# Fused layer kernel: the first stage's outputs normalised and gated bank by bank, one table for ln and exp, and a new order of work on all engines

**Profiler page.** How to read it: one execution, slowest core, us unless ns; L and a number is a source line. 1 busy time by engine, 2 the same in 40 slices (tenths; PEclk the granted TensorE clock), 3 DMA queues, 4 the chain that set the end, 5 groups by cost and what they waited for, 6 DMA issues and landing times. The chain is left out here.

```text
span 3041.2 us, 62526 instructions
## 1 busy us (share of the span) xinstructions
PE 2866.5 (94%) x22877; PEld 1805.0 (59%) x22878; DVE 2282.8 (75%) x4028; ACT 1867.4 (61%) x3491; POOL 689.7 (23%) x964
## 2 busy tenths in 40 slices
PE   5999999986999999999999999998978999999997
PEld 4777777774333333333333333336767888888886
DVE  5777776774999999999999999976876555555553
ACT  3666666662888888888888888885533222222221
POOL 2222222222000000000000000001102555555554
PEclk7899998986999999999999999998889999999999
DMA  1223322224222222222222222216742333333332
GB/s 46 84 98 112 110 99 98 103 79 131 60 74 72 87 67 67 66 73 72 67 63 71 72 70 67 64 44 189 238 137 73 51 52 50 50 52 50 50 52 37
DMA packets 170749, 243.11 MB, mean 80 GB/s; under 512 B 30920, under 2 KB 118240, under 8 KB 170512
## 3 DMA queue, kind: packets, MB, share of 16 engines
q1 hardware_dynamic: 121920, 170.57, 18.0%
q0 software_dynamic: 31152, 52.33, 8.7%
q10 hardware_dynamic: 17440, 16.98, 1.7%
HBM read 126.53 MB, written 111.21 MB: 78 GB/s over the span
## 5 line engine op out<-in xcount | busy, mean ns | idle before, releaser
L1030 DVE TENSOR_REDUCE b_mxq<-b_p_m 128x1 f32<-128x1024 f32 x1024 | 1220.8, 1221 | 76.3 <-PE b_p_m L1057 67.1
L964 ACT ACTIVATE b_probs<-b_p_e 128x512 f32<-128x512 f32 x2048 | 1105.8, 597 | 140.4 <-PE b_p_e L1110 36.6
L1057 PE MATMUL b_p_m<-b_kst,b_qst 64*128 64x512 f32 x1536 | 568.2, 449 | 0.8 <-DVE b_mxq L1030 0.8
L1110 PE MATMUL b_p_e<-b_qst,b_kst 64*128 64x512 f32 x1536 | 559.9, 444 | 0.2 <-ACT b_probs L964 0.2
L1082 PE MATMUL b_p_o<-b_probs,b_vst 128*32 128x256 f32 x6160 | 481.9, 390 | 0.5 <-ACT b_probs L964 0.4
L1110 PEld LDWEIGHTS b_p_e<-b_qst,b_kst 64*128 64x128 f32 x1536 | 236.4, 184 | 312.5 <-ACT b_probs L964 266.1
L1851 ACT COPY d_hT<-d_p_h 128x512 f32<-128x512 f32 x136 | 79.8, 587 | 401.4 <-PE d_p_h L1944 386.6
L1082 PEld LDWEIGHTS b_p_o<-b_probs,b_vst 128*32 128x32 f32 x6160 | 126.3, 108 | 243.6 <-issue 133.1
L1821 POOL DMA_INDIRECT out_dram<-d_y,d_to x136 | 217.7, 1601 | 199.5 <-DVE d_y L1895 97.4
L1952 PE MATMUL d_p_y<-w2T,d_hT 128*128 x1088 | 257.1, 379 | 1.5 <-ACT d_hT L1851 1.5
L1057 PEld LDWEIGHTS b_p_m<-b_kst,b_qst 64*128 64x128 f32 x1536 | 234.0, 185 | 15.8 <-DVE b_mxq L1030 12.4
(11 more groups left out here) (317 smaller groups left out, 4582.4 us busy)
## 6 DMA issues: line engine op xcount, KB each, us to landing
b_qst<-qk_d SPq DMA_DIRECT2D x288, 64.0 KB
b_kst<-qk_d SPq DMA_DIRECT2D x288, 64.0 KB
qk_d<-a_hi SPq DMA_DIRECT2D x32, 512.0 KB, 2.8
qk_d<-a_lo SPq DMA_DIRECT2D x32, 512.0 KB, 3.8
v_d<-a_v_s SPq DMA_DIRECT2D x16, 1024.0 KB, 4.6
o_d<-b_oT POOLq DMA_DIRECT2D x63, 256.0 KB, 2.7
b_vst<-v_d SPq DMA_DIRECT2D x48, 256.0 KB
raw<-in_L_ffn_w_dram SPq DMA_DIRECT2D x24, 512.0 KB, 5.1
```

The lines of the kernel that those rows point to most:

```text
L964: nc.scalar.activation(probs[(2 * step + e % 4 // 2) % BUFS][:, (e % 2) * 512:(e % 2 + 1) * 512], p_e[(slot(e) if more1 else e) % EB][:], ...
L1030: V_.reduce_max(mxq[half][:, h, qt:qt + 1], p_m[j % 2][:], AX.X).then_inc(s["m_red"], 1)
L1057: mm(p_m[j % 2][:, kh * 512:(kh + 1) * 512], qst[r][rows(h), qt * P:(qt + 1) * P], kst[r][rows(h), kh * 512:(kh + 1) * 512], start=True, s ...
L1110: mm(p_e[u % EB][:], kst[r][rows(h), kt * P:(kt + 1) * P], qst[r][rows(h), a * 512:(a + 1) * 512], start=True, stop=True).then_inc(s["e_ps ...
```

**Starting point.**

| | us |
|---|---|
| median of three runs | 3040.33 |
| profiled execution, its own time | 3042.93 |
| span of the profile | 3041.2 |
| TensorE busy | 2866.5 (94%) |
| VectorE busy | 2282.8 (75%) |
| ScalarE busy | 1867.4 (61%) |
| GpSimd busy | 689.7 (23%) |

**Computes.**

```python
x = x + _L0_attn_ref(_layernorm(x), Wq, Wk, Wv, Wg, Wgk1, Wgk2, bgk2, Wout, rms_w)
x = x + _L0_ffn_ref(_layernorm(x), ln1_w, ln2_w, wq, wk, wv, wo, gate_w, w1, w2, w3)

def _L0_attn_ref(x, ...):
    q, k, v = heads(x @ Wq), heads(x @ Wk), heads(x @ Wv)          # 4 heads, 32 keys, 64 values each
    g = jnp.maximum(jax.nn.log_sigmoid(x @ Wgk1 @ Wgk2 + bgk2) / 16.0, -3.0)
    o = _gla_scan(q, k, v, heads(g))                               # S = S * exp(g) + k v; o = q S
    o = o * jax.lax.rsqrt(jnp.mean(o * o, axis=-1, keepdims=True) + 1e-5) * rms_w
    o = o.reshape(B, N, 256) * jax.nn.silu(x @ Wg)
    return o @ Wout
# _L0_ffn_ref: rmsnorm, q/k/v projections, softmax attention with 16 heads, wo, and 8 experts of which 2 are taken
```

**Patch.** The outputs are squared, summed, rooted and gated in two parts, one for each of the two PSUM banks that hold them, and they are multiplied by the gate G straight from PSUM, which does away with ScalarE's copy of them. ScalarE loads one table that has both ln and exp ahead of the gate. The second pair of the softmax attention's values goes from between the projections q and k to behind the transposes of the keys. The roots for x1 are reordered, its normalised tiles are released one by one and transposed tile by tile, and the lists of all engines get a new order. The tile `mask` shares the memory of `o2`. The guards `if not 0 <= n < N: return` are left out below.

```diff
-    mask = sb("mask", [P, HT])
...
+    mask = o2[:].rearrange("p t d -> p (t d)")[:, 0:HT]
...
         for n in bodies:
             store_projection(n - 1, 1, "st_k")
-            store_values(n - 1)
             if n == N - 1:
                 load_first_pair()
             store_sum(n)
+            store_values(n - 1)
             store_projection(n, 0, "st_q")
...
-        def output_squares(h):
-            act.wait_ge(s["o_ps"], h + 1)
-            A.activation(o2[:].rearrange("p t d -> p (t d)"), p_g[:, 0:2].rearrange("p a c -> p (a c)"), ACT.Square, scale=DV ** -0.5).then_inc(s["o2_done"], 1)
-
-        def outputs(h):
-            A.copy(o_s[:].rearrange("p t d -> p (t d)"), p_g[:, 0:2].rearrange("p a c -> p (a c)")).then_inc(s["o_s_done"], 1)
-
-        def gate(f):
...
+        def output_squares(h, part):
+            act.wait_ge(s["o_ps"], 2 * h + part + 1)
+            A.activation(o2[:, 2 * part:2 * part + 2].rearrange("p t d -> p (t d)"), p_g[:, part], ACT.Square, scale=DV ** -0.5).then_inc(s["o2_done"], 1)
+
+        def gate_table(f):
+            A.preload_act_table_set("natural_log_exp_and_others")
...
+        def gate_absolute(f):
...
+        def gate_exponential(f):
...
+        def gate_logarithm(f):
...
-        def q_k(f):
+        def query(f):
...
+        def key(f):
...
         def decays(f):
+            act.wait_ge(s["cum_done"], f + 1)
+            A.activation(e_cum[:], cum[:], ACT.Exp)
+            A.activation(decay[:], cum[:].rearrange("p (c j) -> p c j", j=C)[:, :, C - 1], ACT.Exp).then_inc(s["exps"], 1)
             act.wait_ge(s["tail_done"], f + 1)
             A.activation(e_tail[:], tail[:], ACT.Exp).then_inc(s["exps_tail"], 1)
-            A.activation(e_out[:], rel[:], ACT.Exp, scale=-1.0)
-            A.activation(e_in[:], rel[:], ACT.Exp).then_inc(s["exps_rel"], 1)
-            A.activation(e_cum[:], cum[:], ACT.Exp)
-            A.activation(decay[:], cum[:].rearrange("p (c j) -> p c j", j=C)[:, :, C - 1], ACT.Exp).then_inc(s["exps"], 1)
+            act.wait_ge(s["rel_done"], f + 1)
+            A.activation(e_in[:], rel[:], ACT.Exp)
+            A.activation(e_out[:], rel[:], ACT.Exp, scale=-1.0).then_inc(s["exps_rel"], 1)
...
         def attention_input(h):
+            act.wait_ge(s["xrT_ps"], h + 1)
             for k in range(2):
-                act.wait_ge(s["xrT_ps"], 2 * h + (k + 1))
                 A.mul(xrT[:, k], p_g[:, 2 + k], ln1w_s[:, k:k + 1]).then_inc(s["xrT_done"], 1)
...
         for n in bodies:
+            input(n + 1)
+            output_squares(n, 0)
             rounded(n - 1, 3)
-            input(n + 1)
-            output_squares(n)
+            gate_table(n + 1)
+            output_squares(n, 1)
+            gate_absolute(n + 1)
             values(n - 1, 0)
-            outputs(n)
-            gate(n + 1)
-            values(n - 1, 1)
-            q_k(n + 1)
+            gate_exponential(n + 1)
+            query(n + 1)
+            gate_logarithm(n + 1)
+            key(n + 1)
             gated(n)
             decays(n + 1)
             values_and_gate(n + 1, range(T))
             keys(n + 1)
+            values(n - 1, 1)
             attention_input(n)
             rounded(n, 0)
...
-        def squares(h):
-            dve.wait_ge(s["o2_done"], h + 1)
-            V_.reduce_sum(ss[:], o2[:].rearrange("p t (h v) -> p (t h) v", h=H), AX.X).then_inc(s["ss_done"], 1)
+        def squares(h, part):
+            dve.wait_ge(s["o2_done"], 2 * h + part + 1)
+            V_.reduce_sum(ss[:, 8 * part:8 * part + 8], o2[:, 2 * part:2 * part + 2].rearrange("p t (h v) -> p (t h) v", h=H), AX.X).then_inc(s["ss_done"], 1)
+
+        def gated_outputs(h, part):
+            dve.wait_ge(s["o_ps"], 2 * h + part + 1)
+            dve.wait_ge(s["vg_taken"], h * T + T)
+            V_.tensor_tensor(o_s[:, 2 * part:2 * part + 2].rearrange("p t d -> p (t d)"), p_g[:, part],
+                             G[h % 2][:, 2 * part:2 * part + 2].rearrange("p t d -> p (t d)"), ALU.mult).then_inc(s["oG_done"], 1)
...
-        def outputs(h):
-            dve.wait_ge(s["rs_done"], h + 1)
-            dve.wait_ge(s["o_s_done"], h + 1)
-            ov = o_s[:].rearrange("p t (h v) -> p (t h) v", h=H)
-            V_.tensor_tensor(ov, ov, rs[:].rearrange("p (a o) -> p a o", o=1).to_broadcast([P, T * H, DV]), ALU.mult).then_inc(s["on_done"], 1)
-            dve.wait_ge(s["on_done"], h + 1)
-            dve.wait_ge(s["vg_taken"], h * T + T)
-            V_.tensor_tensor(o_s[:], o_s[:], G[h % 2][:], ALU.mult).then_inc(s["og_done"], 1)
+        def outputs(h, part):
+            dve.wait_ge(s["rs_done"], 2 * h + part + 1)
+            dve.wait_ge(s["oG_done"], 2 * h + part + 1)
+            ov = o_s[:, 2 * part:2 * part + 2].rearrange("p t (h v) -> p (t h) v", h=H)
+            V_.tensor_tensor(ov, ov, rs[:, 8 * part:8 * part + 8].rearrange("p (a o) -> p a o", o=1).to_broadcast([P, 2 * H, DV]), ALU.mult).then_inc(s["og_done"], 1)
...
             V_.tensor_tensor_scan(cum[:], keep[:], zm[:], 0.0, ALU.mult, ALU.add).then_inc(s["cum_done"], 1)
             dve.wait_ge(s["cum_done"], f + 1)
             cc = cum[:].rearrange("p (c j) -> p c j", j=C)
-            V_.tensor_tensor(rel[:].rearrange("p (c j) -> p c j", j=C), cc,
-                             cc[:, :, C // 2 - 1:C // 2].to_broadcast([P, NC, C]), ALU.subtract)
             V_.tensor_tensor(tail[:].rearrange("p (c j) -> p c j", j=C),
                              cc[:, :, C - 1:C].to_broadcast([P, NC, C]), cc, ALU.subtract).then_inc(s["tail_done"], 1)
+            V_.tensor_tensor(rel[:].rearrange("p (c j) -> p c j", j=C), cc,
+                             cc[:, :, C // 2 - 1:C // 2].to_broadcast([P, NC, C]), ALU.subtract).then_inc(s["rel_done"], 1)
...
         def attention_input(h):
-                last = V_.tensor_scalar(xr[:, t], x1[:, t], mvb[:, t, 0:1], roots[:, 1, t:t + 1], ALU.subtract, ALU.mult)
-            last.then_inc(s["xr_done"], 1)
+                V_.tensor_scalar(xr[:, t], x1[:, t], mvb[:, t, 0:1], roots[:, 1, t:t + 1], ALU.subtract, ALU.mult).then_inc(s["xr_done"], 1)
...
         for n in bodies:
+            input_low(n + 1)
+            squares(n, 0)
+            gated_outputs(n, 0)
             rests(n - 1, (2, 3))
             if n + 2 > 0:
                 statistics(n + 2)
-            input_low(n + 1)
-            squares(n)
+            squares(n, 1)
+            gated_outputs(n, 1)
+            layer_norm(n - 1)
             gate_minimum(n + 1)
-            outputs(n)
+            outputs(n, 0)
+            outputs(n, 1)
             gates(n + 1)
             running_sums(n + 1)
             if n + 2 > 0:
...
             attention_input(n)
             within_chunks(n + 1)
             attention_input_low(n)
-            layer_norm(n)
             states(n + 1)
             rests(n, (0, 1))
...
-        def output_roots(h):
-            pool.wait_ge(s["ss_done"], h + 1)
-            g.tensor_scalar(rs[:], ss[:], EPS, None, ALU.add).then_inc(s["rs_eps"], 1)
-            pool.wait_ge(s["rs_eps"], h + 1)
-            g.tensor_tensor(rs[:], rs[:], mhalf[:], ALU.pow).then_inc(s["rs_done"], 1)
+        def output_roots(h, part):
+            at = slice(8 * part, 8 * part + 8)
+            pool.wait_ge(s["ss_done"], 2 * h + part + 1)
+            g.tensor_scalar(rs[:, at], ss[:, at], EPS, None, ALU.add).then_inc(s["rs_eps"], 1)
+            pool.wait_ge(s["rs_eps"], 2 * h + part + 1)
+            g.tensor_tensor(rs[:, at], rs[:, at], mhalf[:, at], ALU.pow).then_inc(s["rs_done"], 1)
...
         def input_roots(h):
-            g.tensor_scalar(roots[:, 1], mvb[:, :, 1], 1.0 + EPS, EPS * EPS, ALU.mult, ALU.add)
+            g.tensor_scalar(roots[:, 1], mvb[:, :, 1], 1.0 + EPS, EPS * EPS, ALU.mult, ALU.add).then_inc(s["roots_eps"], 1)
+            pool.wait_ge(s["roots_eps"], 2 * h + 1)
+            g.tensor_tensor(roots[:, 1], roots[:, 1], mhalf[:, 0:T], ALU.pow).then_inc(s["roots_done"], 1)
             g.tensor_scalar(roots[:, 0], mvb[:, :, 1], EPS, None, ALU.add).then_inc(s["roots_eps"], 1)
-            pool.wait_ge(s["roots_eps"], h + 1)
-            g.tensor_tensor(roots[:, 1], roots[:, 1], mhalf[:, 0:T], ALU.pow).then_inc(s["roots_done"], 1)
+            pool.wait_ge(s["roots_eps"], 2 * h + 2)
             g.tensor_tensor(roots[:, 0], roots[:, 0], mhalf[:, 0:T], ALU.pow).then_inc(s["root0_done"], 1)
...
         for n in bodies:
-            output_roots(n)
+            output_roots(n, 0)
+            output_roots(n, 1)
             if n + 2 > 0:
                 front_root(n + 2)
...
-            if tiles[-1] == T - 1:
-                last.then_inc(s["o_ps"], 1)
+            last.then_inc(s["o_ps"], 1)
 
         def gated_transposes(h):
-            pe.wait_ge(s["og_done"], h + 1)
+            pe.wait_ge(s["og_done"], 2 * h + 2)
             if h > 0:
-                pe.wait_ge(s["v_done"], 2 * h)
+                pe.wait_ge(s["v_done"], 2 * h - 1)
```

(66 more changed lines are left out.)

**After the run.** The kernel now needs 2.2% less time.

The changed kernel takes 2973.74 us (median of 4 runs, 2972.35 to 2977.02) against 3041.56 us of before (4 runs): a ratio of 0.9777, 95% interval 0.9761 to 0.9794, or 67.8 us less. Its profiled execution took 2974.94 us.

The account below looks back on a forecast made before the run. First-stage bodies of 41.1 us were taken as bound by TensorE's nearly closed list, with late waits for xr and qt. Terms summed to an estimated 3.3 us a body, times 15.5: 51 us off, 2989 us, range 2962 to 3022 us.

Parts of the forecast that it names:

- Its point of attack: First stage, late in a body: TensorE's waits for xr (37.1 us) and qt (17.5 us) over 15 bodies, 3.6 us a body.
- The values product moved, 1.45 us: Second values product leaves the stretch ahead of the output projection for the late gap; chain starts about 1.45 us earlier.
- The saved tables and the removed copy: On ScalarE: tables saved (1.28 us each) and removed copy bring decays and qt earlier, but give no time themselves.
- The order of the roots, one step of 0.57 us: Roots on GpSimd, behind the output projection: reordering takes one 0.57 us step out of the chain to xr.
- Transposes tile by tile, 1.3 us: TensorE's transposes of 1.84 us can overlap the making of xr, worth about another 1.3 us.
- The clock, "may return 1 us": TensorE after its wait: four products take 2.08 us, against 1.10 us where busy; less idling may return 1 us.
- The states hold back part: VectorE's state recurrence follows the transposes by only about 2.8 us, which can hold back part of the gain.
- The way to a slower kernel: Second bank's sums wait on VectorE, gated outputs 5 us later: gain lost plus 1.5 us a body, 3063 us; slower 0.09.

**Why the prediction was right, and which terms it mis-sized.**

The main cause of the 67.8 us is that TensorE no longer stands waiting for xr, the normalised tiles of x1 that it transposes: 37.1 us of such waits over 15 bodies went to none, and only the last body still waits, 3.7 us. The shortened chain behind the output projection does that: the root for xr first, xr released tile by tile, and its transposes tile by tile. Put into the kernel before by itself the chain gains 37 us (ratio 0.9886), and taken out of the changed kernel it costs 53 us. It also brings nearly all that the clock gives: with the chain alone TensorE's busy time is 2851.3 us, against 2866.5 before and 2850.3 after.

The prediction was 2989 us (2962 to 3022), 51 us less than before; measured are 2973.74 us, 67.8 us less. Its point of attack held: the two waits late in a body, for xr and for qt, were what the change could win, and both have gone. A body went from 41.5 to 37.2 us (between the squares of the last outputs of the first and the sixteenth piece, 622.8 and 557.8 us for 15 bodies): 4.3 us, where the prediction counted 3.3. Point by point:

- **The values product moved, 1.45 us: right only in company.** The prediction added it as a term of its own. Moved by itself in the kernel before it gains nothing (ratio 0.9995, 0.9985 to 1.0004), as TensorE then waits 19.1 us in 15 bodies for the gated outputs. On top of the chain, the head (outputs in two parts, one table, new lists) without the move is worth as little: 3005.49 us, the same as with the chain alone (3005.30 us). The chain and the move without the head take 2995.91 us, some 9 us less, with overlapping intervals of the ratios. All three take 2973.74 us. So move and head together bring some 31 us on top of the chain, because the head delivers the gated outputs about as early as the moved product lets TensorE ask for them: in the bodies shown they are complete 5.43 us after the last product of the outputs instead of 8.21, and TensorE waits 24.7 us for them without the head and 2.7 us with it. Move and head without the chain bring only some 12 us (3027.12 us, ratio 0.9961).
- **The saved tables and the removed copy, needed for qt but without time of their own: missed.** The wait for qt goes with the move alone, from 17.5 to 1.2 us, and stays at 17.5 us with the head but without the move. What the head serves is the gated outputs, and with chain and move in place it is worth 22 us (2995.91 against 2973.74 us).
- **The order of the roots, one step of 0.57 us: the term that was too small.** Taking back that order alone cost 33.6 us (3007.36 against 2973.74 us), some 2.2 us in each of 15 to 16 bodies. The prediction read the step on GpSimd and not what came after it there. The step itself gave less: from the first constant to xr it is 2.00 us instead of 2.33, as the power that xr needs takes 1.33 us instead of 1.04. But before, the fourth tile of xr took 1.353 us and the others 0.41, and xr took 2.33 us in all; it ended at 423.51 us, just after GpSimd's product qh (422.10 to 423.37). With the root for xr taken first, xr is through as qh starts (420.50 and 420.48 us), each tile takes 0.40 us and xr takes 1.39 us, 0.94 us less. Most of the rest is clock: the trace with the old order is 31.3 us longer than that with the new one, and 15.4 us of this are a longer busy time of TensorE (2865.7 against 2850.3 us).
- **Transposes tile by tile, 1.3 us: right.** They end 0.49 us behind xr instead of 1.90, which is 1.4 us. With the old order of the roots, taking them back as well costs another 20 us (3027.12 against 3007.36 us), 1.3 us a body; with the new order they were not taken back by themselves.
- **The clock, "may return 1 us": named, but not put into the sum.** Before, TensorE's granted clock was 0.59 over the 8.4 us after its wait. In the body shown after the change it stays at 1.00, and TensorE's busy time falls from 37.57 to 35.68 us, by 1.89 us. Over the whole span the busy time falls by 16.2 us, about 1.0 us a body, and the idle time by 52 us, about what the forecast was for all: the excess over the forecast is about the size of the clock's part.
- **The states hold back part: hardly.** The wait for them was 1.6 us in all beyond that of the start.
- **The way to a slower kernel, gated outputs 5 us later because the second bank's sums stand behind other work of VectorE: did not come.** TensorE waits for them once, 2.7 us, in the last body.

That the product qh held the fourth tile, and not the power, can be read in the kernel before (timeline of a usual body, of the last body but one, and of the last):

```profile
421.12 1.16 POOL L567 TENSOR_TENSOR a_roots<-a_roots,a_mhalf 128x4 f32<-128x4 f32 x1
421.18 2.33 DVE L430 TENSOR_SCALAR a_xr<-a_x,a_mvb,a_roots 128x256 f32<-128x256 f32 x4 [1.25 <-POOL a_roots L566]
422.10 1.27 POOL L574 TENSOR_TENSOR a_qh<-a_q_s,a_e_cum 128x512 f32<-128x512 f32 x1
...
669.94 4.11 DVE L430 TENSOR_SCALAR a_xr<-a_x,a_mvb,a_roots 128x256 f32<-128x256 f32 x4 [1.25 <-POOL a_roots L566]
670.85 1.26 POOL L574 TENSOR_TENSOR a_qh<-a_q_s,a_e_cum 128x512 f32<-128x512 f32 x1
672.06 0.95 POOL L588 MEMSET qst<- 128x1024 f32 x1
672.95 0.95 POOL L589 MEMSET kst<- 128x1024 f32 x1
...
716.11 1.16 POOL L567 TENSOR_TENSOR a_roots<-a_roots,a_mhalf 128x4 f32<-128x4 f32 x1
716.17 1.38 DVE L430 TENSOR_SCALAR a_xr<-a_x,a_mvb,a_roots 128x256 f32<-128x256 f32 x4 [1.73 <-POOL a_roots L566]
```

The last body has no next piece and so no qh. The power stands beside xr as ever, and all four tiles take 0.404 to 0.411 us. In the body ahead of it GpSimd fills two tiles behind qh, until 673.90 us; there the longest tile of xr took 3.132 us, and xr ended at 674.05.

The Trainium skill (SBUF — State Buffer, section "SBUF: two separate sides") says that VectorE and GpSimd share one pair of ports under an exclusive lock, for a VectorE instruction in a two-port mode or with two SBUF inputs: whichever starts first has the pair for its whole instruction, and the other waits. The trace agrees for the product qh, 128x512, behind which the fourth tile took 1.353 us instead of 0.41. It differs for the power on four columns, 1.16 us long, beside which three tiles ran at 0.41 us each; there the measurement decides. In which mode the tiles of xr run, no run here shows.

Open: no run separates the one table from the outputs in two parts within the head, none has the head alone in the kernel before, and why the clock still falls in some bodies of the changed kernel is not known.

**What to carry to other kernels.**

Look for the chain that releases the engine that waits, and read also what else starts on its helper engines while it runs: a small step out of that chain can move a later instruction out of its way. Work moved into a gap pays in full only if what stands behind the place that it left can start earlier; otherwise the wait moves there. Removing an idle gap of TensorE can be worth more than the gap, as some of the slower clock behind it goes as well (here 16 us of busy time beside 52 us of idle time), so count both.

**What was not expected of the hardware.**

A VectorE tile operation of 0.41 us took 1.353 us when a GpSimd product of 1.27 us on 128x512 started ahead of it, in the kernel before and wherever the old order of the roots stood, and 3.132 us in a body of the kernel before where two fills followed that product; with the new order the longest of all 64 was 0.43 us. In the changed kernel with the old chain, a body with a wait of about 2.3 us had a granted clock of 0.87 and 38.65 us of busy TensorE, against 1.00 and 35.68 us in a body of the changed kernel with waits of 0.4 us. The length of the wait does not decide it alone: in the kernel before, a body with waits of 3.6 us had 0.92 and 37.53 us.
